# A macaron transformer block: attention scores in 64-row matmul pairs over two banks, new orders on four engines

**Profiler page.** The page is one execution under the profiler, slowest core; times in us unless marked ns, Lnnn a source line. Parts: engine busy times, 40 slices in busy tenths (PEclk is TensorE's granted clock), DMA queues, the critical chain, the costliest instruction groups (busy, mean ns, idle before and its releaser), DMA issues.

```text
span 64.4 us, 2192 instructions; the slowest of 8 cores (63.4 to 64.4 us)
## 1 busy us (share of the span) xinstructions
PE 58.7 (91%) x790; PEld 43.9 (68%) x790; DVE 47.9 (74%) x143; ACT 41.1 (64%) x94; POOL 28.0 (43%) x73
## 2 busy tenths in 40 slices
PE   2994999999999999999999999999999999969950
PEld 2984699988787655568449554876663985859830
DVE  4257298979939999999999999990756205999930
ACT  2501865666486495558976599839999965784400
POOL 2957980555989999960000000007266600422000
DMA  0688700000000000000000000000000000000112
GB/s 0 155 94 198 227 6 0 0 0 10 0 5 0 15 0 0 5 10 0 0 0 0 10 0 0 0 0 0 10 0 0 0 10 0 0 0 0 51 41 81
DMA packets 2218, 1.50 MB, mean 23 GB/s; under 512 B 496, under 2 KB 2208, under 8 KB 2208
## 3 DMA queue, kind: packets, MB, share of 16 engines
q1 hardware_dynamic: 2064, 1.29, 8.9%
q10 hardware_dynamic: 144, 0.07, 0.3%
HBM read 1.09 MB, written 0.26 MB: 21 GB/s over the span
## 4 chain that ended last, share of the span: by engine, by line
PE 85%; DMA 6%; DVE 3%; issue 1%; SPq 1%
PE banks L306 78%; DMA x_rows<-x 6%; PE banks L338 5%; PE banks L476 2%; DVE back_h L645 1%; SPq L280 1%; DVE attended L697 0%; DVE ln_bn L624 0%; DVE y L661 0%; DVE rden L692 0%; DVE ln_xn L633 0%
## 5 line engine op out<-in xcount | busy, mean ns | idle before, releaser
L563 ACT ACTIVATE probs<-banks 128x512 f32<-128x512 f32 x36 | 19.3, 612 | 4.3 <-PE banks L306 4.1
L681 DVE TENSOR_REDUCE m_part<-banks 128x4 f16<-128x512 f32 (+3 forms) x36 | 20.1, 618 | 0.4
L306 PE MATMUL banks<-q_rows,k_diag 128*128 128x512 f16 (+1 forms) x40 | 12.3, 357 | 0.0
L306 PE MATMUL banks<-k_diag,q_rows 128*128 128x512 f16 (+3 forms) x40 | 11.7, 346 | 0.0
L782 POOL TENSOR_SCALAR inner_var<-inner_mv 128x1 f32<-128x1 f32 x4 | 0.9, 224 | 21.0 <-DVE inner_mv L628 21.0
L306 PE MATMUL banks<-probs,v_diag 128*32 128x128 f32 (+1 forms) x320 | 9.5, 263 | 0.0
L306 PEld LDWEIGHTS banks<-probs,v_diag 128*32 128x32 f32 x320 | 8.1, 110 | 0.5 <-ACT probs L563 0.3
L786 POOL TENSOR_TENSOR ln_rstd<-ln_var,neg_half 128x1 f32<-128x1 f32 x12 | 7.0, 582 | 0.8
L306 PEld LDWEIGHTS banks<-k_diag,q_rows 128*128 128x128 f16 x40 | 3.9, 96 | 5.1 <-issue 2.4
L306 PE MATMUL banks<-warm_zeros 128*128 128x128 f16 x40 | 5.0, 306 | 1.2 <-DVE warm_zeros L581 1.2
L306 PEld LDWEIGHTS banks<-q_rows,k_diag 128*128 128x128 f16 x40 | 3.8, 97 | 2.1 <-issue 0.5
(11 more groups left out here) (113 smaller groups left out, 124.8 us busy)
## 6 DMA issues: line engine op xcount, KB each, us to landing
out<-y SPq DMA_DIRECT2D x4, 64.0 KB, 1.7
wg_i<-wg SPq DMA_DIRECT2D x1, 192.0 KB, 4.5
wu_i<-wu SPq DMA_DIRECT2D x1, 192.0 KB, 5.0
wd_i<-wd SPq DMA_DIRECT2D x1, 192.0 KB, 5.1
x_rows<-x SPq DMA_DIRECT2D x1, 128.0 KB, 3.8
bias_f<-bias SPq DMA_DIRECT2D x1, 72.0 KB, 3.9
x_rows<-x ACTq DMA_DIRECT2D x1, 64.0 KB, 2.8
x_rows<-x SPq DMA_DIRECT2D x1, 64.0 KB, 2.6
```

The lines of the kernel that those rows point to most:

```text
L306: return mm(ps, w, x, start=start, stop=True, skip_group_check=True)
L563: return activate(probs[i][:, e, :], bank("logits", i, e), ACT.Exp)
L681: return v.tensor_reduce(o, bank("scores", i, c)[:, 0:ROWS * (z - a)].rearrange("p (a u b k) -> p a b u k", a=PAIRS, b=IN_PAIR, k=KB), AX. ...
```

**Timings so far.**

| what | value |
|---|---|
| time, median of 3 | 67.5 us (67.13 to 67.63) |
| profiled execution, span of its slowest core | 64.4 us (all cores 63.4 to 64.4) |
| TensorE (PE) busy | 58.7 us, 91% |
| VectorE (DVE) busy | 47.9 us, 74% |
| ScalarE (ACT) busy | 41.1 us, 64% |
| GpSimd (POOL) busy | 28.0 us, 43% |
| granted TensorE clock, either die | 1.000 and 0.999 |

**Computes.**

```python
def attn(x, Wq, bq, Wk, bk, Wv, bv, ln_g, ln_b, Wo, bo):   # 16 query heads = 4 groups x 4 KV heads, 8 wide
    q = (x @ Wq + bq).reshape(b, n, 4, 4, 8) / 8 ** 0.5
    k = (x @ Wk + bk).reshape(b, n, 4, 8)
    v = (x @ Wv + bv).reshape(b, n, 4, 8)
    logits = einsum('bghnd,bmhd->bghnm', q, k)              # causal mask, then softmax
    out = einsum('bghnm,bmhd->bghnd', softmax(logits), v)
    return (layernorm(out) * ln_g + ln_b) @ Wo + bo

def ffn(x):                                                 # 128 -> 384 -> 128, int8-valued weights
    return (silu(x @ wg.T) * (x @ wu.T)) @ wd.T

x = x + 0.5 * ffn(layernorm(x))                             # x: 512 x 128 on a core
x = x + attn(layernorm(x))
x = x + 0.5 * ffn(layernorm(x))
```

**Patch.** The contraction rows are laid out by pairs of heads, 64 rows for each pair. `scores` and `logits` become two matmuls of 64 rows each, one for each half of the rows, into two neighbouring banks ("/23" names banks 2 and 3). One `rmax` or one `exp` then reads both banks, up to 1,024 columns: 24 `rmax` in place of 40, and 20 `exp` in place of 36. The maxima are no longer written into `q_rows` by four rows: `mq` copies `q_rows` through PSUM with an identity matmul, adds the turned maxima there, and `m_rows` copies all 128 rows out to `q_shifted`, for units of two blocks. The steps `exp` and `mix` go by the same units. For the layer norms the epsilon comes from an additional triple in `bn_aggr`, and the GpSimd step `var_eps` is gone. `k_diag` is one instruction. All four orders are new; nine zero matmuls (`warm`) stand between the turns of `ln1` and one stands in attention.

```diff
+HALF = P // PAIRS
+UNITS = TOKENS // WIDE
+PART = 8
+SLOT_ROWS = IN_PAIR * HD
+M_ROW = 3 * SLOT_ROWS
...
+    warm.25/7 warm.26/7 warm.27/7 warm.28/7 warm.29/7 turn.ln1.1/6 turn.ln1.0/0 warm.30/7 warm.31/7 warm.32/7 warm.33/7
+    warm.34/7 warm.35/7 warm.36/7 warm.37/7 warm.38/7 warm.39/7 turn.ln1.2/6 gate.front.0/0 gate.front.1/1 up.front.0/2
+    up.front.1/3 up.front.2/6 turn.ln1.3/0 gate.front.2/4 down.front.0.0/1 down.front.1.0/5 gate.front.3/4 up.front.3/1
...
+    q.2/6 v.2/1 scores.1.0/23 scores.3.0/45 turn.ln2.3/0 q_spread.1/1 scores.2.0/23 k.2/0 q.3/6 scores.0.0/45 scores.6.0/23
+    scores.7.0/01 k.3/6 mq.0/4 mq.1/5 q_spread.2/6 scores.5.0/23 logits.1.0/45 warm.40/7 scores.10.0/01 v.1/6 mq.3/2
+    logits.0.0/45 mix.1.0 scores.4.0/23 logits.3.1/01 scores.11.0/45 mix.0.0 mix.1.1 mq.2/6 logits.3.0/23 scores.9.0/01
...
+    spread.1 power.ln1.0 power.ln1.1 power.ln1.2 masks.2 masks.0 power.ln1.3 masks.4 pair.0 masks.1 spread.0 v_weights.0
+    ident16.0 masks.3 k_weights.0 m_zero.0 power.ln2.0 power.ln2.1 masks.5 power.ln2.2 power.ln2.3 q_split.1 k_diag.0 q_rest.1
...
+def score_parts(t):
+
+    return [(a, min(a + PART, t + 1)) for a in range(0, t + 1, PART)]
+
+
+def groups(w):
+
+    return [[u for u in (e, e + 1) if u <= w] for e in range(0, w + 1, 2)]
...
+        triples = sb("triples", [len(source), TILES, 9])
...
+        q_shifted = sb("q_shifted", [BLOCKS, G, KB], F16)
...
+            def scores(t, c):
+
+                a, z = score_parts(t)[c]
+                pe.wait_ge(*after_all("k_diag", [(j,) for j in range(a // PER_TILE, (z - 1) // PER_TILE + 1)]))
+                pe.wait_ge(*after("spread_copy", t // PER_TILE))
+                pe.wait_ge(done["masks"], 6)
+                begin("scores", t, c)
+                ps, n = banks("scores", t, c), WIDE * (z - a)
+                for pair in range(PAIRS):
+                    r = slice(HALF * pair, HALF * pair + HALF)
+                    last = part(ps[:, pair, 0:n], q_rows[r, t, :, :], k_diag[r, a:z, :, :], start=True)
                 if z == t + 1:
...
+            def mq(w):
+
+                if NTH["mq", w] == 1:
                     pe.wait_ge(*after("ident16", 0))
-                pe.wait_ge(*(after("m_all", i) if i else after_all("rmax", 0, score_parts(0))))
-                ps = begin("mturn", i)
-                for j in range(PER_TILE):
-                    last = part(ps[3 * KB:3 * KB + H, ROWS * j:ROWS * j + ROWS], m_all[:, PER_TILE * i + j, :], ident16[:, :], start=True)
-                return last
-
-            def logits(i, e):
-
-                pe.wait_ge(*after("m_rows", i))
-                ps = begin("logits", i, e, known=[("m_rows", i)])
-                for u, a, c in prob_parts(i)[e]:
-                    n, t = width(i, u), max(2 * u, PER_TILE * i)
-                    last = part(ps[:, c:c + n], k_diag[:, a, 2 * u:2 * u + 2, :, :], q_rows[:, t:PER_TILE * (i + 1), :, :],
-                                start=(c == 0))
-                    if 2 * u >= PER_TILE * i:
-                        last = part(ps[:, c:c + 2 * ROWS], mask_t[:, :],
-                                    eye.rearrange("p (t q) -> p t q", t=2).unsqueeze(2).to_broadcast([P, 2, G, KB]))
-                return last
-
-            def mix(i, n):
-
-                u, a = KEY_BLOCKS[i][n]
-                e, c = EXP_OF[i, u, a]
-                pe.wait_ge(*after("exp", i, e))
+                blocks = (2 * w, 2 * w + 1)
+                pe.wait_ge(*(after("m_all", w) if blocks[0] >= PART else after_all("rmax", [(t, 0) for t in blocks])))
+                ps = begin("mq", w)
+                part(ps[:, 0:2 * ROWS], ident16[:, :], q_rows[:, blocks[0]:blocks[1] + 1, :, :], start=True)
+                for j, t in enumerate(blocks):
+                    last = part(ps[:, ROWS * j:ROWS * j + ROWS], m_stat[:, t, :], ident16[:, :])
+                return last
+
+            def logits(w, e):
+
+                pe.wait_ge(*after("m_rows", w))
+                begin("logits", w, e, known=[("m_rows", w)])
+                ps = banks("logits", w, e)
+                for n, u in enumerate(groups(w)[e]):
+                    for pair in range(PAIRS):
+                        r = slice(HALF * pair, HALF * pair + HALF)
+                        last = part(ps[:, pair, 2 * ROWS * n:2 * ROWS * (n + 1)], k_diag[r, 2 * u:2 * u + 2, :, :],
+                                    q_shifted[r, 2 * w:2 * w + 2, :, :], start=(n == 0))
+                if w in groups(w)[e]:
+                    n = groups(w)[e].index(w)
+                    for pair in range(PAIRS):
+                        r = slice(HALF * pair, HALF * pair + HALF)
+                        last = part(ps[:, pair, 2 * ROWS * n:2 * ROWS * (n + 1)], mask_t[r, :],
+                                    eye[r, :].rearrange("p (t q) -> p t q", t=2).unsqueeze(2).to_broadcast([HALF, 2, G, KB]))
+                return last
+
+            def mix(w, u):
+
+                i = w // 2
+                pe.wait_ge(*after("exp", w, u // 2))
                 pe.wait_ge(*after("v_copy", u // 2))
...
+                if FIRST_MIX[i] == ("mix", w, u) and i != MIX_ORDER[0]:
...
-                e_rows = probs[i][:, e, c:c + width(i, u)].rearrange("p (t g q) -> p g t q", g=G, q=KB)
-                skip = P - width(i, u) // G
-                for g in range(G):
-                    last = part(mix_sums[KB * g:KB * g + KB, P * a + skip:P * a + P], v_diag[:, u, a, :], e_rows[:, g, :, :],
-                                start=(n == FIRST_MIX[i]))
+                for a in range(PAIRS):
+                    rows = probs[w][:, u // 2, a, u % 2, :].rearrange("p (t y z) -> p y t z", t=2, y=2)
+                    for y in range(2):
+                        r = KB * (2 * a + y)
+                        last = part(mix_sums[r:r + KB, P * (w % 2):P * (w % 2) + P], v_diag[:, u, a, :], rows[:, y, :, :],
+                                    start=(FIRST_MIX[i] == ("mix", w, u)))
...
+            def m_rows(w):
+                act.wait_ge(*after("mq", w))
+                return copy(q_shifted[:, 2 * w:2 * w + 2, :, :].rearrange("p t g q -> p (t g q)"), bank("mq", w)[:, 0:2 * ROWS])
+
+            def exp(w, e):
+                act.wait_ge(*after("logits", w, e))
+                n = len(groups(w)[e])
+                return activate(probs[w][:, e, :, 0:n, :].rearrange("p a n c -> p a (n c)"), banks("logits", w, e)[:, :, 0:2 * ROWS * n], ACT.Exp)
 
...
+            v.memset(triples[:, :, :, 6:8], 0.0)
+            v.memset(triples[:, :, :, 8:9], D * EPS).then_inc(eps_set, 1)
...
+                return v.scalar_tensor_tensor(out=k_rows[:, PER_TILE * i:PER_TILE * (i + 1), :].rearrange("p u c -> p (u c)"), in0=k_half[:, i, :],
+                                              scalar=par("not_low"), in1=bank("k", i)[:, 0:P], op0=ALU.mult, op1=ALU.add)
+
+            def rmax(t, c):
+                a, z = score_parts(t)[c]
+                dve.wait_ge(*after("scores", t, c))
+                dve.wait_ge(*after("m_zero", 0))
+                o = m_cols(slice(t, t + 1))[:, 0, :, :] if t < PART else m_part[:, t - PART, c, :].rearrange("p (a b) -> p a b", a=PAIRS)
+                return v.tensor_reduce(o, banks("scores", t, c)[:, :, 0:WIDE * (z - a)].rearrange("p a (u b k) -> p a b u k", b=IN_PAIR, k=KB),
                                        AX.XY, ALU.max)
 
-            def m_all_(i):
-                dve.wait_ge(*after_all("rmax", i, score_parts(i)))
-                t = slice(PER_TILE * i, PER_TILE * (i + 1))
-                return v.tensor_reduce(m_all[:, t, :], m_part[:, t, :, 0:i + 1], AX.X, ALU.max)
+            def m_all_(w):
+                blocks = (2 * w, 2 * w + 1)
+                dve.wait_ge(*after_all("rmax", [(t, c) for t in blocks for c in range(2)]))
+                return v.tensor_reduce(m_cols(slice(blocks[0], blocks[1] + 1)),
+                                       m_part[:, blocks[0] - PART:blocks[1] + 1 - PART, :, :].rearrange("p t c (a b) -> p t a b c", a=PAIRS), AX.X, ALU.max)
 
...
-            def var_eps(name, i):
+            def power(name, i):
                 pool.wait_ge(*after("aggr", name, i))
-                return g_.tensor_scalar(ln[name]["var"][:, i:i + 1], ln[name]["mv"][:, i, 1:2], EPS, None, ALU.add)
-
-            def power(name, i):
-                pool.wait_ge(*after("var_eps", name, i))
-                return g_.tensor_tensor(ln[name]["rstd"][:, i:i + 1], ln[name]["var"][:, i:i + 1], neg_half[:, :], ALU.pow)
+                pool.wait_ge(half_set, 1)
+                return g_.tensor_tensor(ln[name]["rstd"][:, i:i + 1], ln[name]["mv"][:, i, 1:2], neg_half[:, :], ALU.pow)
```

More of the change, by code:

```diff
@@ L48 @@
[L48 to L59, removed]
@@ new lines @@
+    logits.0.0/45 mix.1.0 scores.4.0/23 logits.3.1/01 scores.11.0/45 mix.0.0 mix.1.1 mq.2/6 logits.3.0/23 scores.9.0/01
+    logits.2.1/45 q_spread.3/6 scores.10.1/23 mix.3.1 scores.8.1/01 scores.11.1/45 logits.2.0/23 scores.8.0/01 oturn.0/6 v.3/4
```

(93 more changed lines are left out.)

163 lines of the change are left out of this document (68 added, 95 removed).

**Forecast.** TensorE bounds attention before; afterwards VectorE and then ScalarE would. 67.5 less 4.2 us in attention and 0.3 us at the end gives 63.0; the forecast said 63.2 us, range 61.3 to 66.0.

**Outcome.** Run time went down by 5.7%.

The kernel takes 63.72 us after the change (median of 4 runs, 63.49 to 63.92) against 67.56 us before it (median of 4): a ratio of 0.9426, with a 95% interval of 0.9378 to 0.9474. It is faster by 3.8 us.

What follows compares the result with a forecast made beforehand.

Steps and rivals of the forecast that it cites:

- the two 64-row halves run side by side: TensorE in attention: paired halves on different array rows and banks overlap, saving some 13 of some 28 us.
- what bounds attention afterwards: Attention: TensorE needs some 23 us and no longer bounds; VectorE about 22.5 us, then ScalarE 7.5 us, do.
- 1.5 us of friction: Attention: added because only three pairs of banks go round, each held over 1 us by each reader.
- a stretch that took 35.7 us before: Attention from 17.5 to 53.2 us of the kernel before, forecast at 31.5 us, a gain of 4.2.
- about 28 us for scores, logits and masks: TensorE in attention: full-width scores and logits 10.7 and 8.8 us, plus narrower ones and masks; about half goes.
- The identity matmuls: TensorE in attention: additional matmuls that give about 1 us of the gain back.
- The fixed cost of 16 reductions and 16 exponentials: VectorE and ScalarE in attention: an estimated 0.1 to 0.15 us each goes, 2 us on either engine.
- the variance step of GpSimd: At the end: the missing step, 0.24 us each, saves perhaps 0.3 us.
- The strongest way to the other side: Attention: halves run serially, TensorE keeps 28 us, pays identity matmuls and starves on banks; about 69.5 us; slower by over 1%: 0.07.

**Why the prediction was right in its result and wrong in a step.**

**The result.** Forecast were 63.2 us, a range of 61.3 to 66.0, and a chance of 0.88 for faster by over 1%; measured were 63.72 us, ratio 0.9426. Time and direction hold.

**The main cause, as forecast: the two 64-row halves run side by side.** A matmul of 128 rows and 512 columns took 215 ns to the start of the next one; a pair of 64-row halves, with 512 columns each, took 213 ns where another 64-row matmul followed. Scores and logits together went from 16.1 to 9.2 us of TensorE from start to start. With every pair issued twice, and nothing else touched, the new kernel took 70.4 us where the old one took 66.8 us beside it: without that gain the change would be a loss. The Trainium skill, "TensorE: Matmul & The Clock Gate", section "Measured speedup vs the span model", gives a factor of 3.07 for four row tiles. With that, that row tiles overlap, this trace agrees: the pairs bring a factor of 16.1 / 9.2 = 1.75 with their waits.

**The step that failed: what bounds attention afterwards.** The prediction said that TensorE would need some 23 us there and no longer bound it (its own terms, 35.7 - 13 + 1, give 23.7). VectorE and then ScalarE would, with 22.5 + 7.5 = 30 us as their floor and 1.5 us of friction. With the reductions halved, attention stayed at 31.5 us (31.4 without the cut); with the exponentials halved it took 31.1 us, and with both 30.8 us. With every pair issued twice, which is 7.1 us more of TensorE, it grew by 6.4 us. After the change TensorE waits for only about 2.0 us of attention, so in this order no faster reader could have given more than that. TensorE stays nearest to the limit. But ScalarE is close behind: with up to 3.0 us less of TensorE, in the matmuls with the values, attention shortened by 0.5 us only, and TensorE's waits rose to 4.2 us.

**Some luck in the number.** The forecast had 31.5 us for a stretch that took 35.7 us before, a gain of 4.2 us. That is not the 31.4 us measured from the first scores, which took 34.2 us before: the gain there was 2.8 us. Outside attention 0.3 us was forecast and about 1.0 us came, so one miss made up for part of the other.

**Why TensorE stayed: its gain was sized from durations that overlap.** The forecast took about 28 us for scores, logits and masks, from busy times, and about half of that as the gain, 13 us. From start to start they took 19.3 us (16.1 and 3.2 of masks), and gave back 6.9 us. A matmul of 512 columns that is recorded with 378 ns came every 233 ns on average, waits included.

**And its new costs were put too low.** The identity matmuls that copy the queries and add the maxima cost 2.0 us more, forecast as about 1 us; the matmuls with the values cost 0.7 us and the rest of attention 1.4 us, which the forecast put at nothing. The net is 2.9 us of TensorE, not 12. What the forecast did not have at all are changes of shape: going between full matmuls, 64-row matmuls and the column groups of the values adds 0.09 to 0.10 us each time, and attention has 51 such changes after and 15 before, an estimated 3.4 us more. The masks gave nothing, 3.2 us before and after; about 1.0 us of that is such changes, as twelve masks stand right before one now, where one did.

**The fixed cost of 16 reductions and 16 exponentials** was forecast as 2 us of either engine. The busy time shows 1.0 us for the reductions (21.9 to 20.9 us) and 1.1 us for the exponentials (19.3 to 18.2 us). It counts: with the readers split again, one for each bank, attention lengthened by 1.0 us.

**How the 2.8 us of attention divide.** Relieving TensorE alone in the old kernel (half of the columns of scores and logits computed) brought 1.5 us, and wider readers are worth 1.0 us in the new one. The two were measured in different kernels, so they need not add up. The remaining 0.3 us would be the units of two blocks and the new orders, less the identity matmuls and the changes of shape; these were not separated.

**Outside attention** the forecast had 0.3 us, for the variance step of GpSimd that went away, at the end. From the last matmul with the values to VectorE's last output the cores took 9.38 to 9.40 us before and 9.32 or 9.33 us after: 0.07 us. The rest of the difference there is the landing of the output, which varies by core. At the front the mean core reached its first scores 0.4 us earlier, which was not forecast. Ten zero matmuls (not nine) stand between the turns of the first layer norm there; what they are worth was not tried. The slowest core did not start earlier, and the last section shows what its trace has there.

**The strongest way to the other side**, halves that run one after the other and 69.5 us, did not happen; the run with every pair issued twice shows that its price was near the mark (1.0497 x 67.5 = 70.9 us).

**What to carry to other kernels.**

When the contraction has at most 64 rows of content, two matmuls on the two halves of the rows, with two banks, cost the time of one here (213 and 215 ns for 512 columns). But size the gain by the distance from start to start, not by recorded matmul durations, and subtract what is added to lay the rows out that way. Count the changes of matmul shape in the order, too: each took 0.09 to 0.10 us of TensorE here.

Before naming the engine that will bound a stretch next, add up how long the engine that bounds it now really waits: that is the most that faster readers can give. Here three cuts of VectorE's and ScalarE's work brought 0.0 to 0.6 us. Doubling a step's work is a cheap way to learn whether its engine has slack. Cutting it can mislead: a sum from start to start hides work that went behind waits that came.

**What the runs showed of the hardware that was not expected.**

**VectorE stood still at the front on some cores, beside GpSimd's work.** On the slowest core after the change, VectorE and then GpSimd, in the timeline:

```profile
8.36 1.08 DVE L650 TENSOR_SCALAR ln_xn<-x_rows,ln_mv,ln_rstd 128x128 f32<-128x128 f32 x1
9.36 1.62 DVE L613 CAST heads<-small_s 128x2 f16<-128x2 f32 x1
9.85 1.13 DVE L673 TENSOR_TENSOR front_hu<-front_h,banks 128x384 f32<-128x384 f32 x1
```

```profile
8.41 0.30 POOL L756 TENSOR_SCALAR_AFFINE_SELECT mask_s<-warm_zeros 64x128 bf16<-64x128 f16 x1
8.67 0.39 POOL L816 CAST spread<-ident 128x256 f16<-128x256 f32 x1
9.01 0.33 POOL L785 COPY wv_s<-wkv_f 128x16 f32<-128x16 f32 x2
9.29 0.30 POOL L742 CAST ident<-ident 128x128 f16<-128x128 f32 x1
9.54 0.30 POOL L759 TENSOR_SCALAR_AFFINE_SELECT mask_t<-warm_zeros 64x128 bf16<-64x128 f16 x1
9.80 0.25 POOL L776 COPY wk_s<-wkv_f 128x96 f32<-128x96 f32 x1
10.01 0.94 POOL L745 MEMSET m_stat<- 128x1024 f32 x1
```

And the same steps of VectorE on one of the fastest cores, in the same execution:

```profile
7.55 0.34 DVE L650 TENSOR_SCALAR ln_xn<-x_rows,ln_mv,ln_rstd 128x128 f32<-128x128 f32 x1
7.89 0.17 DVE L613 CAST heads<-small_s 128x2 f16<-128x2 f32 x1
8.00 0.56 DVE L673 TENSOR_TENSOR front_hu<-front_h,banks 128x384 f32<-128x384 f32 x1
```

A cast of two columns took 1.62 us in place of 0.17 and ended at 10.98 us, just as the new memset on GpSimd ended (10.95 us). One more core shows the same 1.62 us. In the kernel before, this cast stood later, at 13.5 to 14.6 us, and took 0.16 us on every core. The fast core reached its first scores at 16.9 us, the slow one at 18.9 us, though the conversion of its last weights started only 1.2 us later (8.88 and 7.65 us); the metric takes the slowest core. The Trainium skill, "SBUF — State Buffer", section "Who interferes with whom", says that VectorE's casts and tensor-scalar operations can take a port pair shared with GpSimd, and that the later one then blocks fully. The lengths above agree with that. They are read from the traces alone: no run moved the memset or the masks, so that GpSimd is the cause is not shown.

**A change of matmul shape costs TensorE 0.09 to 0.10 us.** The distance from start to start was 56 ns for a 128-row matmul of 128 columns before another full one, and 151 ns before a 64-row one. A pair of 256 columns took 106 ns before another pair, and 199 ns before a full matmul or a column group. Four column groups of 128 columns took 109 ns before more of them, and 205 ns before another shape.

**A step's sum from start to start is not its work.** With half of the columns, four column groups of the values took mostly 56 ns to the start of the next ones in place of 109 ns. Their sum over attention fell by 1.2 us only, as TensorE's waits grew.
